# Reordered closing steps of a fused two-layer transformer kernel, with GpSimd taking over three groups' inverse roots

## What was changed

Block 30's O, N and Y follow it by 0, 1 and 2 units instead of 2, 4 and 6. The last block's O, N and Y are the first steps after the last unit. L to R of groups 0, 1 and 2 start earlier, and L and R are split: DVE takes the statistics (L, R), GpSimd the inverse root by `root_of` (a power and one Newton step), and a later step (Ls, Rs) scales, on DVE, and for group 2 half of it on ACT. Group 3 keeps the root on DVE. GpSimd also sets the ones that the ternary scale (W) needs, now at its place in the list instead of at the end, and scales its half of groups 0 and 1 there.

```diff
-                after.setdefault(end + 1 + O_LAG, []).append(("O", m))
+                if m == MS - 1:
+                    continue
+                o_lag, n_lag, y_lag = (0, 1, 2) if m == MS - 2 else (O_LAG, N_LAG, Y_LAG)
+                after.setdefault(end + 1 + o_lag, []).append(("O", m))
...
-            for step, e in ((-10, ("L", 0)), (-10, ("L", 1)), (-9, ("W", 0)), (-8, ("T", 0)), (-7, ("T", 1)),
-                            (-6, ("P", 0)), (-5, ("P", 1)), (-4, ("R", 0)), (-3, ("R", 1)),
-                            (0, ("L", 2)), (2, ("Ta", 2)), (3, ("P", 2)), (4, ("R", 2))):
+            for step, e in ((-12, ("L", 0)), (-11, ("L", 1)), (-11, ("Ls", 0)), (-10, ("W", 0)), (-9, ("Ls", 1)), (-9, ("T", 0)),
+                            (-8, ("T", 1)), (-8, ("P", 0)), (-8, ("R", 0)), (-7, ("P", 1)), (-6, ("R", 1)), (-5, ("Rs", 0)),
+                            (-4, ("L", 2)), (-4, ("Rs", 1)), (-2, ("Ls", 2)), (-1, ("Ta", 2)), (-1, ("P", 2)), (-1, ("R", 2))):
                 after.setdefault(NU + step, []).append(e)
...
-            for s in range(min(after), NU + Y_LAG + 2):
+            for s in range(min(after), NU + 1):
...
-            return seq + [("L", 3), ("Ta", 3), ("P", 3), ("R", 3)]
+            last = (2 * B - 1, 1)
+            return seq + [("O", MS - 1), ("N", last), ("Rs", 2), ("Y", last), ("L", 3), ("Ta", 3), ("P", 3), ("R", 3)]
...
+                    elif kind == "W":
+                        pool.wait_ge(load5, 16)
+                        g_.memset(ones, 1.0).then_inc(t_ones, 1)
+                    elif kind in ("L", "R") and k < 3:
+                        t = slice(k * QT, (k + 1) * QT)
+                        pool.wait_ge(x2_statted if kind == "L" else t_statted, k + 1)
+                        root_of(g_, link, newt[:, 1, t], rstd[:, t], newt[:, 0, t]) \
+                            .then_inc(x2_rooted if kind == "L" else t_rooted, 1)
+                        if kind == "R" and k < B:
+                            pool.wait_ge(t_rooted, k + 1)
+                            for i in range(QT * k + QT // 2, QT * (k + 1)):
+                                ins = g_.tensor_scalar(X[:, i, :], X[:, i, :], mv[:, i, 0:1], newt[:, 1, i:i + 1],
+                                                       ALU.subtract, ALU.mult)
+                            ins.then_inc(t_odd, 1)
...
-                pool.wait_ge(load5, 16)
-                g_.memset(ones, 1.0).then_inc(t_ones, 1)
...
-                    elif kind in ("L", "R") and k >= B:
+                    elif kind in ("Ls", "Rs") and k == 2 or kind in ("L", "R") and k == 3:
-                        act.wait_ge(x2_shift if kind == "L" else t_shift, k - B + 1)
+                        act.wait_ge(x2_shift if kind[0] == "L" else t_shift, k - B + 1)
...
+                def scaled(kind, k):
+                    lo, hi = k * QT, (k + 1) * QT
+                    if k >= B:
+                        shifted(lo + QT // 2, hi).then_inc(x2_shift if kind[0] == "L" else t_shift, 1)
+                    for i in range(lo, lo + QT // 2 if k >= B or kind[0] == "R" else hi):
+                        ins = v_.tensor_scalar(X[:, i, :], X[:, i, :], mv[:, i, 0:1], newt[:, 1, i:i + 1],
+                                               ALU.subtract, ALU.mult)
+                    ins.then_inc(x2_ready if kind[0] == "L" else t_normed, 1)
...
+                        statistics(v_, link, lo, hi)
+                        ins = v_.tensor_scalar(rstd[:, lo:hi], mv[:, lo:hi, 1], 1e-5, None, ALU.add)
+                        if k < 3:
+                            ins.then_inc(x2_statted if kind == "L" else t_statted, 1)
+                        else:
+                            link(ins)
+                            link(rsqrt(v_, link, newt[:, 1, lo:hi], rstd[:, lo:hi], newt[:, 0, lo:hi]))
+                            scaled(kind, k)
+                    elif kind in ("Ls", "Rs"):
+                        dve.wait_ge(x2_rooted if kind == "Ls" else t_rooted, k + 1)
+                        scaled(kind, k)
```

More of the change, by code:

```diff
@@ L349, in build @@
         t_abs, t_ones, t_quant = sem("t_abs"), sem("t_ones"), sem("t_quant")
-        t_rstd, t_normed, t_odd = sem("t_rstd"), sem("t_normed"), sem("t_odd")
+        t_normed, t_odd = sem("t_normed"), sem("t_odd")
         load2 = sem("load_latent")
@@ L958, in build @@
         av_cleared = sem("av_cleared")
+        x2_statted, x2_rooted = sem("x2_statted"), sem("x2_rooted")
+        t_statted, t_rooted = sem("t_statted"), sem("t_rooted")
         x2_shift, x2_late = sem("x2_shift"), sem("x2_late")
@@ L1072, in order @@
                     after.setdefault(scanned(end - 1) + 1, []).extend([("M", m), ("split", m)])
-                after.setdefault(end + 1 + O_LAG, []).append(("O", m))
+                if m == MS - 1:
+                    continue
+                o_lag, n_lag, y_lag = (0, 1, 2) if m == MS - 2 else (O_LAG, N_LAG, Y_LAG)
+                after.setdefault(end + 1 + o_lag, []).append(("O", m))
                 if m // 2 % NG == NG - 1:
                     bc = (m // 2 // NG, m % 2)
-                    after.setdefault(end + 1 + N_LAG, []).append(("N", bc))
-                    after.setdefault(end + 1 + Y_LAG, []).append(("Y", bc))
+                    after.setdefault(end + 1 + n_lag, []).append(("N", bc))
+                    after.setdefault(end + 1 + y_lag, []).append(("Y", bc))
             for step, e in batch1_projections():
@@ L1792, in _ @@
                                                 bias=shift[:, i:i + 1])
-                        ins.then_inc(x2_late if kind == "L" else t_late, 1)
+                        ins.then_inc(x2_late if kind[0] == "L" else t_late, 1)
                     elif kind == "q_part0":
@@ L1995, in _ @@
                           .then_inc(ring_dve, 1)
-                    elif kind == "R":
-                        taken(dve, "P", k)
+                    elif kind in ("L", "R"):
+                        if kind == "L":
+                            taken(dve, "Y", (B + k // 2, k % 2))
+                        else:
+                            taken(dve, "P", k)
                         lo, hi = k * QT, (k + 1) * QT
                         statistics(v_, link, lo, hi)
[L2000 to L2022, removed]
@@ L2033, in finish @@
         def finish():
[L2035 to L2043, removed]
             @block.sync
```

## The program it belongs to

```python
x = layernorm(x + retention(x))                     # layer 0, mixer
x = layernorm(x + mla_and_experts(x))               # layer 0, feed-forward
x = layernorm(x + attention(x, 16 heads) @ Wo.T)    # layer 1, mixer   <- its end is reordered
s = max(mean(abs(w)), 1e-5)
x = layernorm(x + x @ (clip(round(w / s), -1, 1) * s).T)   # layer 1, ternary projection <- reordered
```

## Baseline

| | |
|---|---|
| median of 3 runs | 1054.53 us (1050.44 to 1058.23) |
| profiled execution, its own time | 1047.6 us |
| its span | 1045.5 us |
| PE, DVE, ACT, POOL busy | 905.5, 775.0, 662.6, 380.0 us |
| 979 to 992 us: PE, DVE, ACT, POOL busy; granted TensorE clock | 10.70, 11.24, 11.82, 3.38 us; 1.00 |
| 992 to 1012 us | 18.43, 11.79, 15.11, 3.30 us; 1.00 |
| 1012 to 1045 us | 9.75, 17.65, 5.11, 0.00 us; 0.58 |
| last V products on PE | 1010.68 to 1011.73 us |
| last copy of V's bank on ACT | 1011.81 to 1012.41 us |

### One profiled run, no edit

One profiled execution on the slowest core, in us unless ns is written; L12 is line 12 of the kernel. 1 busy time (PEld: TensorE's weight loads), 2 busy tenths in 40 slices (PEclk: granted clock), 3 DMA queues, 4 the chain that ended last, 5 costly groups with the idle time before them and its releaser, 6 DMA issues.

```text
span 1045.5 us, 22808 instructions
## 1 busy us (share of the span) xinstructions
PE 905.5 (87%) x9022; PEld 452.5 (43%) x9022; DVE 775.0 (74%) x1247; ACT 662.6 (63%) x1349; POOL 380.0 (36%) x577
## 2 busy tenths in 40 slices
PE   5999999998669889988798778889988999999872
PEld 3778777778423343334473322326422222222232
DVE  3667776865587677776367499796889999999855
ACT  1554565665337667675446647675767888988961
POOL 2755767777343432124435302242341111112110
PEclk8999999999768999998899989899999999999985
DMA  8000000200500133111320511023106000100000
GB/s 287 1 2 1 1 1 2 72 1 3 144 19 22 42 134 104 37 38 44 115 86 4 182 33 38 5 90 106 51 1 195 20 19 20 37 2 3 4 22 20
DMA packets 49340, 52.50 MB, mean 50 GB/s; under 512 B 8810, under 2 KB 40554, under 8 KB 49076
## 3 DMA queue, kind: packets, MB, share of 16 engines
q1 hardware_dynamic: 44948, 48.12, 14.9%
q0 software_dynamic: 4288, 2.94, 1.1%
HBM read 32.37 MB, written 19.68 MB: 50 GB/s over the span
## 4 chain that ended last, share of the span: by engine, by line
PE 51%; DVE 27%; ACT 8%; issue 7%; POOL 3%; DMA 3%; SPq 1%; DVEq 0%; ACTq 0%; POOLq 0%
DVE arena L1840 19%; PE banks L1523 11%; PE banks L1489 8%; PE banks L1420 5%; ACT arena L1675 4%; PE banks L740 3%; PE banks L485 2%; PE banks L495 2%; PE banks L1598 2%; PE banks L1606 2%; PE banks L673 2%; PE banks L735 1%; ACT arena L521 1%; PE banks L699 1%; PE banks L723 1%
## 5 line engine op out<-in xcount | busy, mean ns | idle before, releaser
L1840 DVE TENSOR_REDUCE arena<-banks 128x2 f32<-128x1024 f32 (+1 forms) x448 | 475.1, 1106 | 91.2 <-PE banks L1427 57.0
L1675 ACT ACTIVATE arena<-banks 128x512 f32<-128x512 f32 (+3 forms) x896 | 444.7, 550 | 146.8 <-PE banks L1489 85.9
L1523 PE MATMUL banks<-arena 128*9 128x256 f32 (+1 forms) x3328 | 258.9, 384 | 8.4 <-ACT arena L1688 6.0
L1489 PE MATMUL banks<-arena 61*128 61x512 bf16 (+4 forms) x896 | 171.8, 375 | 29.7 <-ACT arena L1675 24.5
L1420 PE MATMUL banks<-arena 56*128 56x512 bf16 (+3 forms) x896 | 171.3, 377 | 28.3 <-DVE arena L1840 24.3
L1489 PEld LDWEIGHTS banks<-arena 61*128 61x128 bf16 (+1 forms) x896 | 45.0, 93 | 197.4 <-ACT arena L1675 170.3
L1300 POOL CAST arena<-arena 16x128 bf16<-16x128 f32 x32 | 8.9, 279 | 330.7 <-ACT arena L1743 326.7
L1523 PEld LDWEIGHTS banks<-arena 128*9 128x9 f32 x3328 | 50.2, 89 | 137.2 <-issue 85.5
L1420 PEld LDWEIGHTS banks<-arena 56*128 56x128 bf16 x896 | 45.6, 96 | 53.8 <-DVE arena L1840 47.8
L1310 POOL DMA_DIRECT2D arena<-arena x96 | 55.1, 578 | 10.7 <-POOL arena L1303 9.2
L521 ACT ACTIVATE arena<-banks,arena 128x128 f32<-128x128 f32 x128 | 46.4, 477 | 0.5 <-PE banks L504 0.5
(11 more groups left out here) (235 smaller groups left out, 1389.9 us busy)
## 6 DMA issues: line engine op xcount, KB each, us to landing
arena<-k_products SPq DMA_DIRECT2D x32, 224.0 KB
arena<-q_products SPq DMA_DIRECT2D x64, 112.0 KB
q_products<-arena SPq DMA_DIRECT2D x16, 384.0 KB, 3.4
k_products<-arena SPq DMA_DIRECT2D x16, 384.0 KB, 3.7
arena<-e_w SPq DMA_DIRECT2D x22, 256.0 KB, 3.5
arena<-arena POOLq DMA_DIRECT2D x96, 4.0 KB, 1.7
sorted_rows<-c_pads SPq DMA_DIRECT2D x2, 709.5 KB, 8.1
arena<-sorted_rows SPq DMA_DIRECT2D x2, 709.5 KB, 4.8
```

The costliest lines, as they stand in the source:

```text
L1489: ins = nc.tensor.matmul(bank(S_BANK + (q + par) % SCORES)[:, o:C], Ks[n % NS][rows, x, kt * P:(kt + 1) * P], Qs[n % NS][rows, c, x, o:C], ...
L1523: ins = nc.tensor.matmul(PS[h * VROWS:h * VROWS + VW, AV_BANK, o:end], V[:, b, kt, HG * g + h, :], Pr[u % PROBS][:, h, o:end], start=(kt = ...
L1675: s_.activation(Pr[s % PROBS][:, h, o:C], bank(S_BANK + q % SCORES)[:, o:C], ACT.Exp) \
L1840: v_.tensor_reduce(of, two_banks, AX.X, ALU.max).then_inc(ring_dve, 1)
```

## On the chip

The kernel needs nearly the same time, 0.48% less.

Over 15 runs each, the changed kernel takes 1046.99 us in the median (1043.61 to 1052.61), the kernel before 1052.59 us (1047.33 to 1058.23). The ratio is 0.9952, 95% interval 0.9934 to 0.9970: by that ratio about 5.0 us faster (3.2 to 6.9); the medians themselves lie 5.6 us apart.

A forecast was written before the change was run, and what follows sets the result against it. The prediction took the end to be bound by a string of hand-overs in one fixed order after the last unit. Savings of 9.7 - 3 - 2 = 4.7 us took 1054.5 to about 1050.0 us, range 1043.5 to 1056.

The forecast's parts named there:

- What the new order saves behind the last value products: Closing chain: the last block's output projection, put first in line, starts near 1016.2 us instead of 1025.90, saving 9.7 us.
- two turns (1.1 each): Before the last block's output projection: two turns at 1.1 us each, within about 4.5 us of steps.
- GpSimd's line delays the ones: Before the ternary-scale product: root, split and root precede the ones, set at about 990.4 us; 3 us net lost.
- the slack: Behind the ternary-scale product's wait: later slack may take back 1 us of the about 4 us held.
- Group 2's steps among the last units: Ahead of the last value products: group 2's turn, copy, half its scaling and projection cost about 2 us more.
- The way to a slower kernel: Last units: ScalarE waits for group 2's scaling, exponentials stop some 5 us more; with full 4 us stall, 1056 us.

## Looking back

### Why the prediction was right in its total, and which of its steps were mis-sized

The forecast was a gain of 4.7 us, to 1050.0 us from 1054.5, the median of three runs. Measured over 15 runs each are 1046.99 and 1052.59 us, by their ratio (0.9952) a gain of 5.0 us (3.2 to 6.9). The main cause is the order of the closing steps: the last block's turns and output projection come first behind the last value products, and no longer behind group 2's normalisation, turn and projection. With the old places of block 30's, group 2's and the last block's closing steps put back, and everything else as changed, the kernel took 1.0024 of the time of before (1.0008 to 1.0040). The closing stretch, from ScalarE's copy of the last block's maxima, up to which the kernels do the same steps, to the end, then took 67.0 us instead of 60.9 (64.2 before).

- **What the new order saves behind the last value products: right in kind, too small.** The prediction let the last block's projection start 4.5 us behind those products instead of 14.2, 9.7 us earlier, and all from there on unchanged. The projection started 3.78 us behind them, 10.4 us earlier, and itself took 1.13 us instead of 2.05, so that 11.4 us were won. The steps that failed are "two turns (1.1 each)" and the projection left at its old length. Those lengths were read at a granted clock of 0.50, behind stands of TensorE of 4.5 and 5.1 us. In the changed kernel the clock was 1.00 through the last block's steps (1028.25 to 1033.15 us), and a turn took 0.63 us. The Trainium skill, page "TensorE: Matmul & The Clock Gate", section "What's actually happening", says that the array's default state is throttled, at 1.2 GHz, and that activity releases it to 2.4 GHz. The trace agrees, with 0.50 in the turns behind the stand and 1.00 where TensorE had kept working.
- **GpSimd's line delays the ones: right in kind, its price too small.** The prediction had the root of group 0, the split, the root of group 1 and then the ones in one line, TensorE's ternary-scale product held by them, and 3 us lost ("about 4 us, of which later slack may take 1"). The line was even a little faster than predicted: a root took 2.2 us, not 2.6, the ones came 8.1 us behind the copy of the maxima, not 9.1, and the product was held 3.3 us, not 4. The step that failed is the slack, which gave nothing back: the price grew behind the wait. With only the memset of the ones moved ahead of the roots, the product ran 3.28 us earlier and the last value products ended 5.2 us earlier. The remaining 1.9 us were lost to the low clock, which stood at 0.50 for the 4.6 us behind the wait, where a score matmul pair took 0.61 us instead of 0.39; without the wait it stayed at 1.00. The Trainium skill, page "TensorE: Matmul & The Clock Gate", section "Architectural detail: the array is 16× 32×32, not 1× 128×128", says that GpSimd's queue is strictly first in, first out on each of its cores. The trace agrees: the 0.21 us memset, which needs nothing of the root, starts only as the root ends, at 997.61 us.
- **Group 2's steps among the last units: right, a little small.** The forecast was 2 us, a size given without a working. With the ones out of the way the last value products ended 33.3 us behind the copy of the maxima, 30.47 before: 2.8 us more for all the moved steps. With the turn, projection and last normalisation of group 2 put behind the value products, into the gaps of the last block's steps, 1.8 us of it went, and 0.4 us came back behind them (22.8 us instead of 22.40). So the gain doesn't need these steps ahead of the products, as long as the last block's chain doesn't wait behind them. What remains of the 2.8 us has the size of ScalarE's half of group 2's scaling, 0.87 us; that was not tried by itself.
- **What the prediction left out: the root of group 2 on GpSimd is worth something.** With all three groups' roots on VectorE and the same order, the stretch behind the last value products grew from 22.40 to 25.5 us, because 2.0 us of Newton steps held up the last block's division, and the granted clock fell from 1.00 at the first turn to 0.50 at the second. The prediction had counted GpSimd's roots only as a cost.
- **The way to a slower kernel, forecast at 1056 us, came about in one of its two parts.** The full stall for the ones was there, at 5.2 us even more than its 4. But ScalarE, which was to stand some 5 us for group 2's root behind GpSimd's work for groups 0 and 1, didn't. VectorE did wait 2.04 us for that root, but it was done at 1020.66 us, and ScalarE came to that step only at 1022.4 us.

So the total came out partly by luck, as both sides of the sum were too small: 11.4 us won for 9.7, and 8.0 us lost for 5. By the traces the net is 3.4 us, by the times 5.0 us (3.2 to 6.9); 4.7 us lies between.

The profiled executions themselves, 1045.5 us before and 1050.6 us after, would mislead: the one after was already 8.48 us later at the last block's maxima, where no step had changed.

### What to carry to other kernels

When every engine walks one list in order, a small operand that was long ready (here 0.21 us of memset) can become the last to arrive once other work is put ahead of it on its engine: list all that stands in that engine's line before moving a step there, also steps with nothing to do with the move. Price a step that moves out of a stalled stretch at the clock of the stretch that it moves to (a turn took 0.63 us here, and 1.1 where it was read), and look for what a wait of TensorE costs behind it as well (here 3.3 us more of waiting cost 5.2). Moving the closing chain ahead of other groups' steps saved 8.9 us behind the last products, at 2.7 us ahead of them.

### What the runs showed of the hardware that was not expected

- A wait of TensorE of 4.24 us made the last value products 5.2 us later, although 0.96 us of waiting at this product were there in any case: the granted clock was 0.79 on the mean from 994.6 to 998.0 us, while TensorE stood, and 0.50 from 998.0 to 1002.6 us, in the dense work behind the wait.
- On GpSimd the power of 128x4 elements took 1.03 us in the closing stretch and the whole root 2.2 us, about as long as VectorE's ten small operations for the same root (1.9 to 2.2 us, 0.2 us from start to start).
